# Attention 2 one group ahead in the last steps of a fused layer

### What does this kernel compute?

```python
c  = mix_of_dense(x, type)             # a gate over picked and shared two-layer MLPs
x2 = x + softmax(q1 k1^T / 8) v1 @ Wo + bo          # attention 1, 16 heads of 64, from c
h  = relu(x2 @ W1[sel] + b1[sel]) @ W2[sel] + b2[sel]      # the adapter
u  = layernorm(x2 + h) * gamma[sel] + beta[sel]
y  = layernorm(u) * ln1_w
q, k, v = split(y @ c_attn)                       # attention 2, 16 heads of 8, causal
u2 = u + softmax(mask(q k^T / sqrt(8))) v @ c_proj
z  = layernorm(u2) * ln2_w
out = x2 + u2 + moe(z)                            # top 2 of 8 experts, gelu
```

### What was edited?

In steps 9 to 12, TensorE does the transposes and the scores of attention 2 for group g + 1 where it did group g; group 0 is done at the end of the step before, after the last products with the values. ScalarE's copies of the transposes and DVE's row maxima follow the same order. The first two products with the values come after group 1 instead of group 2. On DVE the adapter's sum and variance come ahead of attention 2's inverses and maxima in a group, and the inverse of the last group goes behind the copies of q, k and v. On Pool the adapter's powers come ahead of attention 2's normalisation.

```diff
@@ -246,6 +246,8 @@
                     (B + 3, 0): (12,), (B + 3, 1): (13,), (B + 3, 2): (14,), (B + 3, "w"): (15,),
                     (B + 4, 0): (16,), (B + 4, 1): (17,), (B + 4, 2): (18,), (B + 4, 3): (19,),
                     (B + 4, "w"): (20,), (B + 4, "d"): (21,), (B + 5, 0): (22,), (B + 5, 1): (23,)}
+
+        ahead_from = B + 1
 
         def at_step(s):
             return [e if 0 <= e < B else None for e in (s + 1, s, s - 1, s - 2, s - 4, s - 5, s - 6)]
@@ -477,9 +479,11 @@
                 for gr_ in range(NG):
                     if n1 is not None:
                         normalise(0, n1, gr_)
+                    if a is not None and gr_ < 2 and step >= ahead_from:
+                        power(gr_, var_done, 2 * a + gr_ + 1, rstd_done)
                     if n2 is not None:
                         normalise(1, n2, gr_)
-                    if a is not None and gr_ < 2:
+                    if a is not None and gr_ < 2 and step < ahead_from:
                         power(gr_, var_done, 2 * a + gr_ + 1, rstd_done)
                 if a is not None:
                     split(a)
@@ -841,15 +845,21 @@
                         down(down_in_slot[slot])
                     if step == 2 and g == 0:
                         gate_out(1)
-                    if c2 is not None:
-                        transpose_probs(1, c2, g)
-                    if n2 is not None:
-                        score2(n2, g)
+                    if step < ahead_from:
+                        if c2 is not None:
+                            transpose_probs(1, c2, g)
+                        if n2 is not None:
+                            score2(n2, g)
+                    elif g + 1 < NG:
+                        if c2 is not None:
+                            transpose_probs(1, c2, g + 1)
+                        if n2 is not None:
+                            score2(n2, g + 1)
                     if a is not None and g == 0:
                         adapter_in(a)
                     if a is not None and g == 1:
                         adapter_out(a)
-                    if c2 is not None and g == 2:
+                    if c2 is not None and g == (2 if step < ahead_from else 1):
                         values2(c2, 0)
                         values2(c2, 1)
                     moe(step, g)
@@ -859,6 +869,12 @@
                 if c2 is not None:
                     values2(c2, 2)
                     values2(c2, 3)
+                if step + 1 >= ahead_from:
+                    _, _, _, _, next_n2, next_c2, _ = at_step(step + 1)
+                    if next_c2 is not None:
+                        transpose_probs(1, next_c2, 0)
+                    if next_n2 is not None:
+                        score2(next_n2, 0)
                 if pn is not None:
                     project(pn, 4)
                 if a is not None:
@@ -1000,8 +1016,10 @@
                         evac_probs(0, c1, g)
                     if n1 is not None:
                         exponentials(0, n1, g)
-                    if c2 is not None:
+                    if c2 is not None and step < ahead_from:
                         evac_probs(1, c2, g)
+                    elif c2 is not None and g + 1 < NG:
+                        evac_probs(1, c2, g + 1)
                     if pn is not None and g < 2:
                         evac_q(pn, g)
                     if slot in up_in_slot:
@@ -1020,6 +1038,10 @@
                 if pn is not None:
                     evac_v(pn, 0)
                     evac_v(pn, 1)
+                if step + 1 >= ahead_from:
+                    next_c2 = at_step(step + 1)[5]
+                    if next_c2 is not None:
+                        evac_probs(1, next_c2, 0)
                 for place in "abcd":
                     for n in chunks_at.get((step, place), ()):
                         gelu(n)
@@ -1274,10 +1296,12 @@
                     if step == 2 and g == 0:
                         gate_max(1)
                         gate_norm(1)
-                    if n2 is not None:
+                    if n2 is not None and step < ahead_from:
                         rowmax(1, n2, g)
                         if g:
                             inverse(1, n2, g - 1)
+                    elif n2 is not None and g == 0:
+                        rowmax(1, n2, 1)
                     if slot in combine_in_slot:
                         combine(combine_in_slot[slot])
                     if c1 is not None and g == 2:
@@ -1287,6 +1311,10 @@
                         dve.wait_ge(x2b_done, a + 1)
                         link(v.tensor_tensor(x3[:, :], b_adapt[:, 256:384], x2b[:, :], ALU.add))
                         variance(0, x3[:, :], var_done)
+                    if n2 is not None and step >= ahead_from and g:
+                        inverse(1, n2, g - 1)
+                        if g + 1 < NG:
+                            rowmax(1, n2, g + 1)
                     if a is not None and g == 3:
                         dve.wait_ge(rstd_done, 2 * a + 2)
                         standardise(1, yn[:, :], u_all[:, a, :])
@@ -1311,6 +1339,10 @@
                 if a is not None:
                     dve.wait_ge(f1_mm, 5 * a + 4)
                     v.tensor_copy(yT[:, :], b_adapt[:, 384:512]).then_inc(yT_done, 1)
+                if step + 1 >= ahead_from:
+                    next_n2 = at_step(step + 1)[4]
+                    if next_n2 is not None:
+                        rowmax(1, next_n2, 0)
                 if c1 is not None:
                     dve.wait_ge(wo_done, c1 + 1)
                     dve.wait_ge(xbo_done, 1)
@@ -1332,6 +1364,8 @@
                     dve.wait_ge(pad_done, 4)
                     v.tensor_copy(v2_heads(v2[a % 4]),
                                   b_adapt[:, 2 * P:3 * P].rearrange("p (j g d) -> p g j d", j=HG, g=NG)).then_inc(v_done, 1)
+                if n2 is not None and step >= ahead_from:
+                    inverse(1, n2, NG - 1)
                 moe_adds(step, "b")
                 if r is not None and r % GM == GM - 1:
                     router_shift(r // GM)
```

### What did one profiled run look like?

How to read it: one execution, slowest core, us unless ns; L and a number is a source line. 1 busy time by engine, 2 the same in 40 slices (tenths; PEclk the granted TensorE clock), 3 DMA queues, 4 the chain that set the end, 5 groups by cost and what they waited for, 6 DMA issues and landing times.

```text
span 349.5 us, 7540 instructions
## 1 busy us (share of the span) xinstructions
PE 318.8 (91%) x2524; PEld 247.9 (71%) x2524; DVE 191.8 (55%) x590; ACT 192.5 (55%) x689; POOL 125.1 (36%) x177
## 2 busy tenths in 40 slices
PE   7999999999999799998989999889899798889896
PEld 6457956665797577676667777567697586768796
DVE  1722234523333685848548466586774977554663
ACT  1222123153563655658598496696967769874132
POOL 3010200011222143445645646567544574233130
PEclk9999999999999989999999999999999999999999
DMA  4996570520007601414041131140502314000000
GB/s 129 294 344 210 167 220 1 151 70 0 2 0 260 87 16 59 81 57 78 24 114 28 37 80 28 50 78 16 114 2 61 56 54 78 0 18 0 2 16 17
DMA packets 51298, 27.05 MB, mean 77 GB/s; under 512 B 26428, under 2 KB 47804, under 8 KB 51132
## 3 DMA queue, kind: packets, MB, share of 16 engines
q1 hardware_dynamic: 50828, 26.49, 29.0%
q10 hardware_dynamic: 432, 0.08, 0.1%
HBM read 21.97 MB, written 3.67 MB: 73 GB/s over the span
## 4 chain that ended last, share of the span: by engine, by line
PE 70%; DVE 11%; ACT 9%; issue 7%; DMA 1%; DVEq 0%; ACTq 0%
PE bank L622 7%; PE bank L658 6%; PE bank L804 6%; PE bank L558 6%; PE pair L640 5%; PE bank L682 5%; PE bank L572 4%; PE bank L534 4%; PE pair L784 4%; PE bank L784 3%; PE bank L625 3%; PE bank L538 3%; PE bank L673 3%; ACT prob L953 2%; ACT sw L953 2%
## 5 line engine op out<-in xcount | busy, mean ns | idle before, releaser
L441 POOL TENSOR_TENSOR prob<-prob,rinv 128x512 f32<-128x512 f32 x32 | 33.3, 1042 | 90.9 <-DVE rinv L1154 90.8
L953 ACT ACTIVATE prob<-pair,negmax 128x128 f32<-128x128 f32 x128 | 45.0, 364 | 18.8 <-DVE negmax L1145 18.8
L963 ACT ACTIVATE probT<-bank 128x512 f32<-128x512 f32 x60 | 35.8, 597 | 6.9 <-PE bank L658 6.7
L1145 DVE TENSOR_REDUCE negmax<-pair 128x4 f32<-128x512 f32 x32 | 22.0, 689 | 24.0 <-PE pair L640 23.8
L804 PE MATMUL bank<-hid_all,xTw 128*128 128x128 f32 x256 | 34.3, 279 | 0.0
L804 PEld LDWEIGHTS bank<-hid_all,xTw 128*128 128x128 f32 x256 | 31.8, 191 | 2.3 <-issue 1.1
L640 PE MATMUL pair<-k,q 64*128 64x128 f32 x256 | 22.9, 297 | 3.6 <-ACT prob L953 3.5
L953 ACT ACTIVATION_READ_ACCUMULATOR prob<-pair,negmax 128x1 f32 x128 | 26.0, 203 | 0.0
L1231 DVE SCALAR_TENSOR_TENSOR sT<-bank,wtok,sT 128x128 f32<-128x128 f32 x64 | 19.5, 344 | 11.5 <-PE bank L804 11.0
L982 ACT ACTIVATE xTw<-pair 128x512 f32<-128x512 f32 x18 | 10.8, 598 | 26.9 <-PE pair L784 23.9
L640 PEld LDWEIGHTS pair<-k,q 64*128 64x128 f32 x256 | 16.8, 186 | 11.2 <-ACT prob L953 5.8
(11 more groups left out here) (186 smaller groups left out, 736.6 us busy)
## 6 DMA issues: line engine op xcount, KB each, us to landing
ew<-in_L_cond_expert_wi SPq DMA_DIRECT2D x8, 512.0 KB, 3.9
ew<-in_L_cond_expert_wo SPq DMA_DIRECT2D x8, 512.0 KB, 5.2
k_dram<-pieces SPq DMA_DIRECT2D x24, 96.0 KB, 1.7
ew<-q_dram SPq DMA_DIRECT2D x24, 96.0 KB
ew<-k_dram SPq DMA_DIRECT2D x24, 96.0 KB
hid_all<-in_L_ffn_w SPq DMA_DIRECT2D x1, 1024.0 KB, 4.8
ew<-edge SPq DMA_DIRECT2D x4, 224.0 KB
sw<-in_L_cond_share_wi SPq DMA_DIRECT2D x3, 256.0 KB, 5.1
```

Source lines behind the costliest of these rows:

```text
L441: g.tensor_tensor(part, part, rinv[t][b % 2][:, heads].unsqueeze(2).broadcast_to([P, HG, P]), ALU.mult).then_inc(norm_done[t], 1)
L953: last = a_(prob[t][b % 2][:, head, :], shown, ACT.Exp, bias=negmax[t][b % 2][:, head:head + 1], accum_out=rowsum[t][b % 2][:, head:head + 1])
L963: a_(probT[t][m % held][:, :, :], probT_bank(t, m)[:, :], ACT.Copy).then_inc(pT_done[t], 1)
L1145: v.tensor_reduce(largest.rearrange("p (c o) -> p o c", o=2), half_score.rearrange("p o (c k) -> p o c k", c=2), AX.X, ALU.max, negate=Tru ...
```

### What were the times without the change?

| | |
|---|---|
| time, median of 3 | 352.14 us |
| time of the profiled execution | 351.31 us |
| its span in the profile | 349.5 us |
| TensorE matmul busy | 318.8 us, 91% |
| TensorE weight load busy | 247.9 us, 71% |
| DVE busy | 191.8 us, 55% |
| ScalarE busy | 192.5 us, 55% |
| Pool busy | 125.1 us, 36% |
| granted TensorE clock, mean | 0.995 of full speed |
| chain that ended last | TensorE 70%, DVE 11%, ScalarE 9%, issue 7% |

### Did it help?

The edit hardly moved the run time (+0.46%).

The changed kernel takes 353.64 us (median; 351.79 to 356.09) against 352.16 us before: a ratio of 1.0046, 95% interval 1.0027 to 1.0065. It became slower by half a per cent where 1% faster was forecast.

A forecast was written before the change was run, and what follows sets the result against it. TensorE, 91% busy, was taken as the bound, with 6.7 us of short waits on the path. Terms of -1.6, -0.2, -1.4 and -0.4 us gave -3.6 us, 3.3 us counted: 348.8 us, between 346.8 and 351.3 us.

The forecast's parts named there:

- moves more than it goes: TensorE gets on about 0.6 us earlier: At a step's head, TensorE's 1.23 us wait shifts to the score of group 2; TensorE gets on about 0.6 us earlier.
- 0.2 us less was forecast: Step 10, second of the four changed steps: estimated at -0.2 us.
- the larger gain forecast for the first of the steps: Step 9: about -1.6 us, 0.78 us paid ahead included, as ScalarE no longer sits 2.16 us for a row maximum.
- for copies and for the adapter: TensorE's late waits in step 9, for ScalarE's copies and for DVE before the adapter's transpose, were to go.
- the group paid ahead: Group 0 taken at the end of the step before: a cost of 0.78 us, from its transposes to the next unit.
- -1.4 us: Step 11, third of the four changed steps: estimated at -1.4 us.
- The -0.4 us for the group already transposed: Step 12, last of the changed steps: -0.4 us because its first group is already transposed.
- The feared rival: Packed queries and keys, needed some 5 us earlier, land late: two 3 us waits, about 355 us; slower had 0.08.

### Why was the prediction wrong?

**The main cause.** The change made the kernel slower, 353.64 us against 352.16 us, because of TensorE's order: running one group ahead, TensorE asks for the score of group 2 while the exponentials of group 0 still read its bank, and everything else in its list stands behind that score. It stood still there for 2.54, 1.89 and 1.89 us in steps 9, 10 and 11. Two things follow from it, and the runs part them. With those waits filled with useless matmuls the granted clock held and the kernel took 352.18 us: by these medians the low clock after the waits costs 1.46 us. With that score moved behind the adapter's second product, the two products with the values and the mixture's unit, which were ready, it took 348.95 us, 3.23 us less than with the waits filled: that is ready work queued behind the wait. In the profiles the score goes on 4.66 us after the start of step 9 in all these versions, and 4.15 or 4.16 us after that of step 10: ScalarE sets this moment, and TensorE's order only decides how much is done by then.

The clock also differs between executions ahead of the change, and that is in the medians. The executions at a mean clock of 1.00 took 350.67 to 350.8 us before (three), 351.59 us with the waits filled (one) and 348.46 to 348.77 us with the score moved (three). By them the order as it was changed costs some 0.9 us even at full clock, and with the score moved about 2.1 us are gained. So the loss is in part the order and in part the clock; how it divides in the median execution is not settled.

**The step that failed first: the score's wait "moves more than it goes: TensorE gets on about 0.6 us earlier".** The wait, its chain and the size were right: in step 10 TensorE left the wait 4.73 us after the step's start before and 4.15 us after it now, 0.58 us earlier, and ScalarE's table load of 1.28 us and the exponentials of group 0 come first. The Trainium skill gives about 1283 ns for a table load (ScalarE: Activation LUTs, "What ACT_TABLE_LOAD costs"); the trace's 1.28 us agrees. What the step left out is the work done by then. Before, two of the mixture's units, of about 1 us each, stood ahead of the wait; now one of them stands behind it. So TensorE got on earlier with less done: the wait grew from 1.23 to 1.89 us, and step 10 took 0.14 us more where 0.2 us less was forecast.

**So the larger gain forecast for the first of the steps did not come either.** ScalarE was to sit no longer 2.16 us there, and the late waits "for copies and for the adapter" were to go. ScalarE's idle time there grew to 3.65 us. The change put the adapter's second product behind the score that waits, so DVE's sum, the first link of the adapter's chain on it, began 6.26 us after the step's start where it began 4.73 us after it before; with the score moved it began 2.56 us after it. Putting the adapter first on DVE and Pool could not help, since its input came late; with that part undone the kernel took 353.52 us, the same. Forecast for step 9, with the group paid ahead in it, were -1.6 us; measured were 2.03 us more for the step and 0.60 us for step 8. Even with the clock held the step took 1.36 us more than before, and with the score moved 0.86 us less.

**The cost that the sum had no term for: the granted clock.** Before, no wait of TensorE in these steps was longer than 1.37 us and the granted clock was 1.00. Now it was 0.62 over the 7.9 us after the wait of 2.54 us and 0.69 over the 5.5 us after that of step 11: in good part the lower of its two levels, 1.2 GHz for 2.4 GHz, as the eight matmuls of one unit show, which took 2.08 us for 1.16 us. The Trainium skill says that TensorE's clock is halved when the engine has been idle and comes back with activity (TensorE: Matmul & The Clock Gate, "What's actually happening"); these two windows agree, while the one behind the wait of 1.89 us in step 10, at 1.00, does not show it. It is not paid in the same measure each time: of 21 executions of the changed kernel, the two with a mean clock of 0.995 took 351.8 and 352.0 us, the six at 0.984 353.6 to 353.8 us, the three at 0.975 355.5 to 356.1 us, and the other ten, at 0.980 to 0.990, 351.9 to 355.5 us. Part of this spread lies ahead of the change.

| us, profiled executions | step 9 | step 10 | step 11 | step 12 to end |
|---|---|---|---|---|
| before | 18.89 | 14.58 | 15.96 | 33.98 |
| changed (an execution of 355.5 us) | 20.92 | 14.72 | 16.93 | 33.46 |
| changed, waits filled | 20.25 | 14.72 | 15.29 | 33.47 |
| changed, score behind ready work | 18.03 | 14.43 | 14.73 | 33.48 |
| changed, DVE and Pool as before | 20.16 | 14.72 | 16.93 | 33.53 |

**The other terms.** For step 10 -0.2 us was forecast, and 0.14 us more came. For step 11 -1.4 us was forecast: it took 0.97 us more, 0.67 us less with the clock held, and 1.23 us less with the score behind the ready work, so the term was there to be had, but not in this order. The -0.4 us for the group already transposed when step 12 begins came, as 0.52 us. That the kernel with the score moved, at 348.95 us, ends close to the 348.8 us forecast does not bear out the sum: its step 9, with the 0.60 us paid ahead, gains 0.26 us, not 1.6.

**The feared rival did not come.** The packed queries and keys, needed earlier, were never what the score waited for: each of its waits in these steps ended with the exponentials.

The profiled executions before and after differ a little ahead of the change as well, 0.88 us by the start of step 8, in code that is the same; so the table compares step by step, and the totals are taken from the medians.

### What carries over to other kernels?

When a piece of work is moved ahead in the list of an engine that runs in order, look at what it can now wait for and at what stands behind it: a wait that used to come after ready work is longer by that work if it comes before it. An order one group ahead with two banks still waits for the bank that is two groups back, so the ready work belongs in between; moving one score in each step turned 353.64 into 348.95 us here. For TensorE a wait can cost more than its length: after two of the three waits of 1.89 to 2.54 us the granted clock fell to 0.62 and 0.69, and a sum over waits alone misses that.

### What did the runs show of the hardware?

The same wait did not always cost clock. In the profiled execution of the changed kernel, and in that with DVE and Pool as before, the 1.89 us wait of step 10 was followed by full clock (1.00 from 280.1 to 307.3 us and from 277.7 to 305.3 us), the 1.89 us wait of step 11 by 0.69 and 0.68. With identity matmuls whose results nobody uses, ending 0.3 us before the wait does, the clock stayed at 1.00 behind all three waits of the profiled execution. What decides between the two waits of 1.89 us stays open.

The low clock did not cost here what the slower matmuls add up to. In step 9 of the changed kernel TensorE took 9.42 us from the waiting score to its wait for the adapter's transpose (272.23 to 281.65 us), at a clock of 0.62 up to 280.1 us, and 7.28 us (271.13 to 278.41 us) with the wait filled and the clock at 1.00, 2.14 us less; yet the step became only 0.67 us shorter (20.92 against 20.25 us), because the adapter's chain on DVE then ended later than TensorE and made it wait 1.76 us in place of 0.29; in step 11, with no such chain beside it, it saved 1.64 us (16.93 against 15.29 us).
